# Fused transformer block on eight cores: the value matmuls of attention A issued in longer runs, with twelve probability banks

## The chip, the cores and the metric

The kernel runs on all 8 cores of one Trainium2 chip. Every core runs the same program on its own data; nothing in the program waits for another core. The metric is the device time in microseconds of the slowest core, as the median of several executions.

## What is computed

The reference is two transformer blocks on `x` of 4 sequences by 1024 tokens by 256 features. The part that matters here is the first attention, cut to its core:

```python
q, k, v = split(layernorm(x) @ w_qkv)        # 8 key heads, 4 query heads each, 8 features
c_out = softmax(q @ ck) @ cv                 # "c": 63 compressed blocks and one memory row
f_out = softmax(rope(q) @ k[selected]) @ v   # "f": the 8 blocks chosen for each query, and its own
s_out = softmax(rope(q) @ k[window]) @ v     # "w": sliding window of 64
out   = gate0 * c_out + gate1 * f_out + gate2 * s_out
x = x + out @ w_out
x = x + ffn(layernorm(x))                    # weights cut to -1, 0, +1 times their mean size
x = x + attn_b(layernorm(x)); x = x + ffn(layernorm(x))
```

## The kernel before

Each core works in stages one after the other: projections and compression (`project_a`), attention A (`attention_a`), a dense stage, attention B, a dense stage. The change touches `attention_a` and the class `Ternary`, which cuts the feed-forward weights inside that stage.

Attention A runs over 8 units (one key head with its 4 query heads each). A unit has 48 score banks, listed in `A_BANKS`: for each of four pairs of query tiles T = 0 to 3 one compressed bank "c", two window banks "w", 4T+2 fine banks "f" (an even and an odd one make a pair) and one half bank "h" for the last diagonal block. For each bank k three things are done:

- `scores(u, k)` on TensorE writes a 128 x 512 bank of scores in bf16 (L958 for "c", L965 for "w", L969 and L974 for "f", L977 and L979 for "h"). There are two PSUM banks for scores, used in turn, so `scores(u, k)` first waits until ScalarE has finished bank k-2.
- `exp_bank(u, k)` on ScalarE (L1054) takes the exponential of the bank into one of `NP` probability banks in SBUF. It waits until the values of bank k-NP are done.
- `values(u, k)` on TensorE multiplies the probabilities in f32 with the values, as four matmuls side by side on column tiles of 32 (L998 for "c", on 64 x 32 tiles; L1003 for "w"; L1008 for "f", once for each pair; L1011 for "h"). They accumulate in one of two PSUM banks. Each f32 matmul shows as two records in the trace.

The softmax's maxima are found ahead, for units later than the one whose scores are worked: a stream of other matmuls (`comp_max` L863, `importance` L873, `window_max` L884, `fine_max` L894 and L899, the output turn L924, and small turns L910, L918) fills a ring of 3 PSUM banks, and VectorE reduces each (L1130, L1133, L1137). `A_PLAN`, a table worked out from weights, says after which bank's scores each of these is issued: about 55 ring items in a unit. No stream of maxima is left for unit 7. The first stream item of the round that belongs to a new unit stands after bank 39 (`comp`, L863) and waits for the DMA that loads the compressed queries; SyncE issues that load (`load_compressed`, L168 and L171) when the maxima turned after bank 28 have been copied and bank 30 has been scored. Between the banks, ScalarE also copies outputs (L1079, L1089) and turned maxima.

TensorE executes its instructions in the order written. The loop before issues the values of bank k-2 directly behind the scores of bank k:

```python
scores(u, k)
if k >= 2 and not (A_BANKS[k - 2][1] == "f" and A_BANKS[k - 2][2] % 2 == 0):
    values(u, k - 2)
```

so that 32 of the 48 positions have a values call, nearly each between two banks of scores. The stream items of position k come behind it.

Of the kernel before, what the change touches and what calls it, by code (L numbers as in the profile page):

```python
# [42 lines left out]
FC = HID // P  # L43
# [152 lines left out]
def project_a(nc, sems, G, I, S):  # L196
# [4 lines left out]
    with ExitStack() as ctx:  # L201
# [75 lines left out]
        with nc.Block() as block:  # L277
# [357 lines left out]
A_BANKS = [(T, kind, i) for T in range(4)  # L635
           for kind, i in [("c", 0), ("w", 2 * T), ("w", 2 * T + 1)]
           + [("f", 2 * kt + gp) for kt in range(2 * T + 1) for gp in range(2)] + [("h", 2 * T + 1)]]
NBANK = len(A_BANKS)
LAST_BANK = [max(k for k, b in enumerate(A_BANKS) if b[0] == T) for T in range(4)]
LAST_C = max(k for k, b in enumerate(A_BANKS) if b[1] == "c")  # L640


A_FINE = []
for _t in range(QT):
    _keys = P * (_t + 1)
# [70 lines left out]
def attention_a(nc, sems, G, I, S):  # L716
# [4 lines left out]
    with ExitStack() as ctx:  # L721
# [7 lines left out]
        Vf = [m.sb(f"Vf{p}", [P, QT, VW]) for p in range(NBUF)]  # L729
        Va = [m.sb(f"Va{p}", [P, QT, VW]) for p in range(NBUF)]  # L730
        Vs = [m.sb(f"Vs{p}", [P, QT, VW]) for p in range(NBUF)]
        NP = 6
        probs = m.sb("A_probs", [P, NP, GRP])
        mxc = m.sb("A_max_comp", [P, GA, QT])
        mx = m.sb("A_max", [P, 2, GA, QT])
# [57 lines left out]
        with nc.Block() as block:  # L793
# [55 lines left out]
            def _(te):  # L849
# [171 lines left out]
                for u in range(UA):  # L1021

                    te.wait_ge(s_m1, 32 * (u + 1))
                    te.wait_ge(s_v, u + 1)
                    for k in range(NBANK):
                        if k == 1:
                            te.wait_ge(s_m2, 64 * (u + 1))
                        scores(u, k)

                        if k >= 2 and not (A_BANKS[k - 2][1] == "f" and A_BANKS[k - 2][2] % 2 == 0):  # L1030
                            values(u, k - 2)
                        if u == UA - 1 and k == TOTAL_AT:

                            te.wait_ge(s_xf, len(A_TURNS))
                            ternary.total(te, turned_total)
                        for at, tag, su, i in A_PLAN:
                            if at == NBANK * u + k:
                                stream(tag, su, i)
                    values(u, NBANK - 2)
                    values(u, NBANK - 1)  # L1040
                for at, tag, su, i in A_PLAN:
                    if at >= NBANK * UA:
                        stream(tag, su, i)
# [294 lines left out]
class Ternary:  # L1338
# [3 lines left out]
    def __init__(self, nc, m, G):  # L1342
        self.nc = nc
        pair = lambda name: [m.sb(f"t_{name}{i}", [P, FC * D]) for i in range(2)]
        self.raw, self.mags, self.negs = pair("raw"), pair("abs"), pair("neg")
        self.ones = m.sb("t_ones", [P, P])
        self.sums, self.mean, self.thr, self.nthr = (m.sb(f"t_{x}", [P, 2]) for x in ("sums", "mean", "thr", "nthr"))
        self.s_w, self.s_v, self.s_m = m.sem("t_loaded"), m.sem("t_steps"), m.sem("t_total")
        self.done = [G["wfc"][:].rearrange("p k h -> p (k h)"), G["wproj"][:].rearrange("p k d -> p (k d)")]

    def load(self, eng, I):

        eng.dma_start(self.raw[0][:].rearrange("p (k h) -> p k h", k=2),
                      I["w_fc"].rearrange("(k p) h -> p k h", p=P)).then_inc(self.s_w, 16)
        eng.dma_start(self.raw[1][:].rearrange("p (k d) -> p k d", k=FC),
                      I["w_proj"].rearrange("(k p) d -> p k d", p=P)).then_inc(self.s_w, 16)

    def take_sums(self, ve):

        nc, mags, raw = self.nc, self.mags, self.raw  # L1360
        nc.vector.memset(self.ones[:], 1.0).then_inc(self.s_v, 1)

        ve.wait_ge(self.s_w, 32)
        for i in range(2):
            nc.vector.scalar_tensor_tensor(out=mags[i][:], in0=raw[i][:], scalar=-1.0, in1=raw[i][:],
                                           op0=ALU.mult, op1=ALU.max).then_inc(self.s_v, 1)
        ve.wait_ge(self.s_v, 3)
        for i in range(2):
            nc.vector.reduce_sum(self.sums[:, i:i + 1], mags[i][:], AX).then_inc(self.s_v, 1)
# [6 lines left out]

    def cut(self, ve, total):

        nc, mags, negs, raw, mean, thr, nthr = self.nc, self.mags, self.negs, self.raw, self.mean, self.thr, self.nthr

        def step(n, op):

            op.then_inc(self.s_v, 1)
            ve.wait_ge(self.s_v, n)

        ve.wait_ge(self.s_m, 1)
        step(6, nc.vector.tensor_scalar(mean[:], total, 1.0 / (D * HID), 1e-5, ALU.mult, ALU.max))
        step(7, nc.vector.tensor_scalar(thr[:], mean[:], 0.7, None, ALU.mult))
        step(8, nc.vector.tensor_scalar(nthr[:], thr[:], -1.0, None, ALU.mult))
        for i in range(2):  # L1390
            nc.vector.tensor_scalar(mags[i][:], raw[i][:], thr[:, i:i + 1], mean[:, i:i + 1],
                                    ALU.is_gt, ALU.mult).then_inc(self.s_v, 1)
            nc.vector.tensor_scalar(negs[i][:], raw[i][:], nthr[:, i:i + 1], mean[:, i:i + 1],
                                    ALU.is_lt, ALU.mult).then_inc(self.s_v, 1)

        ve.wait_ge(self.s_v, 12)
        for i in range(2):
            nc.vector.tensor_tensor(self.done[i], mags[i][:], negs[i][:], ALU.subtract).then_inc(self.s_v, 1)
        ve.wait_ge(self.s_v, 14)


# [1057 lines left out]
```

## Time and profile before

| | us |
|---|---|
| median of three executions | 861.17 |
| lowest and highest | 856.4, 862.23 |
| span of the profiled execution, slowest core (core 0) | 861.8 |
| span of the fastest core in it (core 1) | 844.9 |
| TensorE busy, share of the span | 680.9, 79% |
| VectorE busy | 505.5, 59% |
| ScalarE busy | 382.6, 44% |

The page gives, for the slowest core of one execution, the busy time of each engine, then the costliest groups of instructions by line. A start in the timeline is counted from the first instruction of the span. Matmuls are pipelined: a 512-column bf16 matmul is shown with 0.38 us while the next one starts 0.22 us behind it, so the distance between two starts says what a matmul costs, and the duration does not. "128*32" is the tile of the array, rows times columns.

### The profile page before, as it was taken

The numbers are of one execution on the slowest core, as the hardware profiler recorded it, in microseconds if no ns is written. First come the engines' busy times: TensorE is split into PE (matmuls) and PEld (weight loads), VectorE is DVE, ScalarE is ACT, GpSimd is POOL, SyncE is SP. The second block draws the span as 40 slices with busy tenths as digits, with TensorE's granted clock in tenths as the row PEclk, the third lists the DMA queues.
The fourth block names the chain that finished last, engine by engine and source line by source line (L and its number), as shares of the span: only waits on it lengthen the run. The fifth ranks groups of instructions, "written<-read, shape, count | busy, mean of one in ns | idle before, by whom it ended". The sixth has DMA issues, their size and how long they took to land. (4 is left out here: it accounts for less than half of the span.)

```text
span 861.8 us, 19742 instructions; the slowest of 8 cores (844.9 to 861.8 us)
## 1 busy us (share of the span) xinstructions
PE 680.9 (79%) x6504; PEld 347.4 (40%) x6504; DVE 505.5 (59%) x1142; ACT 382.6 (44%) x712; POOL 86.6 (10%) x207
## 2 busy tenths in 40 slices
PE   3951462597998977989989999978957589998758
PEld 3421320343444423444444443336834344453246
DVE  3674684485876756668767676305453677674042
ACT  1241000264664645556656666852223026666611
POOL 0063000010110200201002011210100000000000
PEclk9975567798998989899999999989977679999989
DMA  7756285201311253013122000007001200300000
GB/s 170 169 158 145 75 182 88 56 2 46 54 39 27 39 147 50 16 47 54 44 34 48 6 3 3 2 19 166 1 0 54 70 29 2 85 1 3 1 0 25
DMA packets 28761, 46.56 MB, mean 54 GB/s; under 512 B 9977, under 2 KB 20569, under 8 KB 26489
## 3 DMA queue, kind: packets, MB, share of 16 engines
q1 hardware_dynamic: 27513, 40.26, 21.2%
q10 hardware_dynamic: 1088, 5.01, 2.6%
q8 instruction: 57, 0.93, 0.5%
q14 instruction: 39, 0.32, 0.1%
q0 software_dynamic: 64, 0.03, 0.1%
HBM read 34.82 MB, written 5.77 MB: 47 GB/s over the span
## 5 line engine op out<-in xcount | busy, mean ns | idle before, releaser
L1054 ACT ACTIVATE A_probs<-A_psum 128x512 f32<-128x512 f32 x384 | 222.7, 596 | 156.8 <-PE A_psum L969 87.3
L1137 DVE TENSOR_REDUCE A_max<-A_psum 128x1 f32<-128x512 f32 (+3 forms) x304 | 188.9, 655 | 65.4 <-PE A_psum L899 45.1
L894 PE MATMUL A_psum<-K,Q 128*128 128x512 bf16 (+3 forms) x384 | 111.9, 341 | 19.0 <-DVE A_max L1137 7.0
L969 PE MATMUL A_psum<-Q,K 128*128 128x512 bf16 x256 | 99.7, 394 | 1.0 <-ACT A_probs L1054 0.2
L2192 DVE TENSOR_REDUCE B_max<-B_psum 128x1 f32<-128x512 f32 x128 | 81.1, 684 | 24.0 <-PE B_psum L2040 23.0
L2174 ACT ACTIVATE B_probs<-B_psum 128x512 f32<-128x512 f32 x128 | 71.9, 596 | 45.4 <-PE B_psum L2040 44.6
L1008 PE MATMUL A_psum<-A_probs,Vf 128*32 128x256 f32 x1024 | 85.3, 406 | 0.0
L894 PEld LDWEIGHTS A_psum<-K,Q 128*128 128x128 bf16 x384 | 32.7, 98 | 80.8 <-issue 67.7
L863 PE MATMUL A_psum<-A_Kc,Qc 128*128 128x64 bf16 x256 | 16.6, 234 | 57.0 <-DMA Qc<-in_zero_rows 37.6
L2040 PE MATMUL B_psum<-B_Kb,B_Q 128*128 128x512 bf16 (+3 forms) x128 | 46.0, 360 | 13.9 <-PEq L1685 10.2
L1133 DVE TENSOR_REDUCE A_max<-A_psum 128x4 f32<-128x512 f32 x64 | 43.3, 686 | 18.3 <-PE A_psum L884 17.8
L2040 PE MATMUL B_psum<-B_Q,B_Kb 128*128 128x512 bf16 (+3 forms) x128 | 43.0, 343 | 6.0 <-ACT B_probs L2174 5.2
L1130 DVE TENSOR_REDUCE A_max_comp<-A_psum 128x8 f32<-128x512 f32 x32 | 20.6, 687 | 42.7 <-PE A_psum L863 42.7
L899 PE MATMUL A_psum<-A_causal_q,A_identb 128*128 128x128 bf16 (+2 forms) x176 | 44.5, 253 | 0.0
L863 PEld LDWEIGHTS A_psum<-A_Kc,Qc 128*128 128x128 bf16 x256 | 14.0, 124 | 61.2 <-issue 61.0
L2040 PE MATMUL B_psum<-B_corners,B_identb 128*128 128x32 bf16 x256 | 37.1, 183 | 0.0
L2097 PE MATMUL B_psum<-B_probs,B_V 128*32 128x512 f32 x256 | 34.1, 604 | 3.3 <-ACT B_probs L2174 3.3
L1008 PEld LDWEIGHTS A_psum<-A_probs,Vf 128*32 128x32 f32 x1024 | 20.5, 110 | 38.7 <-issue 38.2
L969 PEld LDWEIGHTS A_psum<-Q,K 128*128 128x128 bf16 x256 | 25.0, 99 | 26.7 <-issue 16.7
L884 PE MATMUL A_psum<-K,Q 128*64 128x128 bf16 x512 | 26.8, 236 | 10.4 <-DMA K<-kd 8.0
L1288 POOL TENSOR_TENSOR A_weights<-A_weights,GT 128x24 f32<-128x24 f32 x32 | 7.5, 235 | 231.6 <-DVE A_weights L1218 231.6
L1279 POOL TENSOR_TENSOR A_bias<-A_selected,A_own_bias 128x512 bf16<-128x512 f32 x8 | 10.1, 1263 | 192.8 <-DVE A_selected L1186 192.8
(275 smaller groups left out, 1063.6 us busy)
## 6 DMA issues: line engine op xcount, KB each, us to landing
Q<-qd SPq DMA_DIRECT2D x48, 128.0 KB
Q<-A_biasT SPq DMA_DIRECT2D x8, 512.0 KB, 4.5
qd<-p_split SPq DMA_DIRECT2D x4, 768.0 KB, 5.0
B_Dk<-in_b_dk SPq DMA_DIRECT2D x8, 384.0 KB
K<-kd SPq DMA_DIRECT2D x48, 48.0 KB
Qc<-qd SPq DMA_DIRECT2D x8, 192.0 KB
Qc<-in_qc_rows ACTq DMA_DIRECT2D x2, 640.0 KB, 12.4
Q<-in_zero_rows ACTq DMA_DIRECT2D x2, 640.0 KB, 14.1
```

The source lines that it names most:

```text
L863: last = nc.tensor.matmul(out[:, (GA * t + g) * NBLK:(GA * t + g + 1) * NBLK], Qc[p][:, g, row:row + P], Kc[:, u, :], start=(t == 0 and g ...
L894: last = nc.tensor.matmul(o[:, g, :], Q[p][:, 0, g0 + g, P * t:P * t + P], K[p][:, 0, PAD + lo:PAD + lo + n], start=(g == 0), stop=True, s ...
L899: last = nc.tensor.matmul(o[:, :, P * t - lo:P * t - lo + P], identb[:], caus_q[:].unsqueeze(1).broadcast_to([P, ng, P]), start=False, sto ...
L969: last = nc.tensor.matmul(out, K[p][:, 0, PAD + P * kt:PAD + P * kt + P], Q[p][:, 0, 2 * gp:2 * gp + 2, 2 * P * T:2 * P * (T + 1)], start= ...
L1008: last = nc.tensor.matmul(o[:, 0:2 * P], Vf[p][:, i // 2, :], pr2, start=False, stop=True, skip_group_check=True)
L1054: nc.scalar.activation(probs[:, k % NP, :], psum[:, SCORE_BANK + k % 2, :], ACT.Exp, scale=SCALE_A).then_inc(s_p, 1)
L1133: op = nc.vector.reduce_max(mx[:, 0, :, i], src.rearrange("p (g k) -> p g k", g=GA), AX)
L1137: op = nc.vector.reduce_max(dst, src[:, 0:ng * n].rearrange("p (g k) -> p g k", g=ng), AX)
L2040: return nc.tensor.matmul(out, stationary, moving, start=start, stop=True, skip_group_check=True)
L2097: last = nc.tensor.matmul(psum[32 * g:32 * g + 32, 5 + u % 2, :], V[p][:, kt, :], probs[:, (GB * kt + g) % NP, :], start=(kt == 0), stop=True,
L2174: nc.scalar.activation(probs[:, k % NP, :], psum[:, 3 + k % 2, :], ACT.Exp, scale=SCALE_B).then_inc(s_p, 1)
L2192: nc.vector.reduce_max(mx[:, kh, g, qt:qt + 1], src, AX).then_inc(s_rf, 1)
```

## The change

The constant `VALUE_RUN = 4` groups the banks of a unit into runs of at least four; a run ends where a "c" bank is about to begin, never between the two banks of a pair, and it ends with the last bank of each T. That makes 10 runs in a unit. The values of a whole run are issued together behind the scores of the bank that comes two behind the run's last (`VALUE_LAG = 2`): after banks 7, 12, 17, 22, 26, 31, 36, 40 and 44, and at the unit's end. Each values call keeps its own wait. `NP` goes from 6 to 12. To make room, `Ternary` no longer has buffers of its own for the raw weights and the negative part: the raw weights are loaded into the buffers of the finished ones, and the last steps work in place, with one more wait between them.

```diff
+VALUE_RUN, VALUE_LAG = 4, 2
+def value_runs():
+    runs, run = [], []
+    for k, (T, kind, i) in enumerate(A_BANKS):
+        if kind == "c" and run:
+            runs.append(run)
+            run = []
+        run.append(k)
+        left = LAST_BANK[T] - k
+        if len(run) >= VALUE_RUN and not (kind == "f" and i % 2 == 0) and left > 1:
+            runs.append(run)
+            run = []
+    return runs + [run]
+VALUE_RUNS = value_runs()
+VALUE_BANKS = [[k for k in run if not (A_BANKS[k][1] == "f" and A_BANKS[k][2] % 2 == 0)] for run in VALUE_RUNS]
+VALUES_AFTER = [[j for run, banks in zip(VALUE_RUNS, VALUE_BANKS) if run[-1] + VALUE_LAG == k for j in banks]
+                for k in range(NBANK)]
+VALUES_LAST = [j for run, banks in zip(VALUE_RUNS, VALUE_BANKS) if run[-1] + VALUE_LAG >= NBANK for j in banks]
...
-        NP = 6
+        NP = 12
...
-                        if k >= 2 and not (A_BANKS[k - 2][1] == "f" and A_BANKS[k - 2][2] % 2 == 0):
-                            values(u, k - 2)
+                        for j in VALUES_AFTER[k]:
+                            values(u, j)
...
-                    values(u, NBANK - 2)
-                    values(u, NBANK - 1)
+                    for j in VALUES_LAST:
+                        values(u, j)
...
-        self.raw, self.mags, self.negs = pair("raw"), pair("abs"), pair("neg")
+        self.mags = pair("abs")
...
-        self.done = [G["wfc"][:].rearrange("p k h -> p (k h)"), G["wproj"][:].rearrange("p k d -> p (k d)")]
+        self.raw = [G["wfc"][:].rearrange("p k h -> p (k h)"), G["wproj"][:].rearrange("p k d -> p (k d)")]
...
-            nc.vector.tensor_scalar(negs[i][:], raw[i][:], nthr[:, i:i + 1], mean[:, i:i + 1],
+        ve.wait_ge(self.s_v, 10)
+        for i in range(2):
+            nc.vector.tensor_scalar(raw[i], raw[i], nthr[:, i:i + 1], mean[:, i:i + 1],
...
-            nc.vector.tensor_tensor(self.done[i], mags[i][:], negs[i][:], ALU.subtract).then_inc(self.s_v, 1)
+            nc.vector.tensor_tensor(raw[i], mags[i][:], raw[i], ALU.subtract).then_inc(self.s_v, 1)
```

TensorE in unit 5, before, from the scores of bank 32 to the values of bank 32. L965 and L969 are scores, L998 and L1003 values, L894 stream:

```order
L965 MATMUL A_psum<-Q,K 128x256 x2
L998 MATMUL A_psum<-A_probs,A_Vc 32x256 x4
L894 MATMUL A_psum<-K,Q 128x512
L969 MATMUL A_psum<-Q,K 128x512
L1003 MATMUL A_psum<-A_probs,Vs 32x64 x4
L1003 MATMUL A_psum<-A_probs,Va 32x64 x4
L894 MATMUL A_psum<-K,Q 128x512
L969 MATMUL A_psum<-Q,K 128x512
L1003 MATMUL A_psum<-A_probs,Vs 32x64 x4
L1003 MATMUL A_psum<-A_probs,Va 32x64 x4
```

The same place in the changed kernel, from the scores of bank 33 on, where every line number of the attention is 28 higher (L997 scores, L1026, L1031 and L1036 values, L922 stream, L952 the output turn):

```order
L997 MATMUL A_psum<-Q,K 128x512
L922 MATMUL A_psum<-K,Q 128x512
L997 MATMUL A_psum<-Q,K 128x512
L922 MATMUL A_psum<-K,Q 128x512 x2
L927 MATMUL A_psum<-A_causal_q,A_identb 128x128
L997 MATMUL A_psum<-Q,K 128x512
L922 MATMUL A_psum<-K,Q 128x512
L927 MATMUL A_psum<-A_causal_q,A_identb 128x128
L952 MATMUL A_psum<-ident_f,A_out_cols 128x128 x2
L997 MATMUL A_psum<-Q,K 128x512
L1026 MATMUL A_psum<-A_probs,A_Vc 32x256 x4
L1031 MATMUL A_psum<-A_probs,Vs 32x64 x4
```

Before, each bank of scores is followed by a group of values. In the changed kernel the scores of banks 33 to 36 follow each other with stream items alone between them, and the values of banks 30, 31, 32 and 34 stand together behind bank 36.

TensorE near the end of unit 7, before, where no stream item is left (L969 scores, L1008 values of a pair):

```order
L1008 MATMUL A_psum<-A_probs,Vf 32x256 x4
L969 MATMUL A_psum<-Q,K 128x512 x2
L1008 MATMUL A_psum<-A_probs,Vf 32x256 x4
L969 MATMUL A_psum<-Q,K 128x512 x2
L1008 MATMUL A_psum<-A_probs,Vf 32x256 x4
L969 MATMUL A_psum<-Q,K 128x512 x2
```

The same place in the changed kernel (L997 scores, L1036 values), with nothing between four banks of scores:

```order
L1036 MATMUL A_psum<-A_probs,Vf 32x256 x4
L997 MATMUL A_psum<-Q,K 128x512 x4
L1036 MATMUL A_psum<-A_probs,Vf 32x256 x8
L997 MATMUL A_psum<-Q,K 128x512 x4
L1036 MATMUL A_psum<-A_probs,Vf 32x256 x8
```

Two banks of scores and one pair's values took turns before; now it is four banks of scores and then two pairs' values.

Over the eight units TensorE goes from one kind of tile to another 606 times in the old order and 357 times in the new one, counted from the first scores of unit 0 to the last output turn.

## Rows read from the trace of the kernel before

**Rows 1.** The cores: span and mean granted TensorE clock.

```profile
core 0: 861.8 us, clock 0.889
core 1: 844.9 us, clock 0.905
```

**Rows 2.** Busy time by stretch: units 1, 5, 6, 7 of attention A.

```profile
core 0: us, PE busy (x) PEld busy (x) DVE busy (x) ACT busy (x) POOL busy (x), PEclk, DMA share, GB/s
...
221.30:275.60 54.30, 50.95 (x612) 23.08 (x610) 38.59 (x93) 31.68 (x61) 7.31 (x20) 0.94 0.22 41
...
444.50:492.60 48.10, 46.95 (x570) 20.72 (x568) 35.54 (x85) 31.19 (x59) 7.32 (x20) 1.00 0.21 37
492.60:536.30 43.70, 43.16 (x478) 17.42 (x474) 31.93 (x51) 29.83 (x58) 5.15 (x17) 1.00 0.01 3
536.30:571.60 35.30, 33.73 (x392) 11.77 (x390) 8.09 (x13) 28.92 (x56) 7.32 (x19) 1.00 0.01 2
```

**Rows 3.** The page's costliest groups, attention A.

```profile
L1054 ACT ACTIVATE A_probs<-A_psum 128x512 f32<-128x512 f32 x384 | 222.7, 596 | 156.8 <-PE A_psum L969 87.3
L1137 DVE TENSOR_REDUCE A_max<-A_psum 128x1 f32<-128x512 f32 (+3 forms) x304 | 188.9, 655 | 65.4 <-PE A_psum L899 45.1
...
L1008 PE MATMUL A_psum<-A_probs,Vf 128*32 128x256 f32 x1024 | 85.3, 406 | 0.0
...
L863 PE MATMUL A_psum<-A_Kc,Qc 128*128 128x64 bf16 x256 | 16.6, 234 | 57.0 <-DMA Qc<-in_zero_rows 37.6
```

**Rows 4.** Timeline of TensorE's matmuls: start, duration, line, row*column tile, shape, count.

```profile
301.01 0.38 PE L969 MATMUL A_psum<-Q,K 128*128 128x512 bf16 x1
301.32 0.64 PE L1008 MATMUL A_psum<-A_probs,Vf 128*32 128x256 f32 x8
301.89 0.39 PE L894 MATMUL A_psum<-K,Q 128*128 128x512 bf16 x1
...
303.29 0.64 PE L1008 MATMUL A_psum<-A_probs,Vf 128*32 128x256 f32 x8
303.74 0.28 PE L918 MATMUL A_psum<-A_identb,A_maxsplit_comp 128*32 128x128 bf16 x2
```

**Rows 5.** The same timeline in unit 5, banks 33 to 36.

```profile
477.18 0.38 PE L969 MATMUL A_psum<-Q,K 128*128 128x512 bf16 x1
477.49 0.32 PE L1003 MATMUL A_psum<-A_probs,Vs 128*32 128x64 f32 x8
...
477.85 0.39 PE L894 MATMUL A_psum<-K,Q 128*128 128x512 bf16 x1
478.07 0.38 PE L969 MATMUL A_psum<-Q,K 128*128 128x512 bf16 x1
...
480.19 0.41 PE L924 MATMUL A_psum<-ident_f,A_out_cols 128*128 128x128 f32 x2 [0.30 <-DVE A_max L1137]
```

**Rows 6.** Timeline of all engines in unit 7, banks 41 to 44.

```profile
566.17 0.77 PE L969 MATMUL A_psum<-Q,K 128*128 128x512 bf16 x2
566.53 0.10 PEld L969 LDWEIGHTS A_psum<-Q,K 128*128 128x128 bf16 x1 [0.27 <-issue]
566.71 1.09 ACT L1054 ACTIVATE A_probs<-A_psum 128x512 f32<-128x512 f32 x2 [0.29 <-PE A_psum L969]
...
567.45 0.86 PE L969 MATMUL A_psum<-Q,K 128*128 128x512 bf16 x2
567.91 0.10 PEld L969 LDWEIGHTS A_psum<-Q,K 128*128 128x128 bf16 x1 [0.38 <-issue]
```

**Rows 7.** Timeline, unit 4: SyncE's loads of compressed queries.

```profile
423.74 1.97 SPq L168 DMA_DIRECT2D Qc<-qd  x3
425.75 0.35 SPq L171 DMA_DIRECT2D Qc<-in_zero_rows  x1
```

**Rows 8.** Timeline, unit 4: TensorE's first matmul that needs that load.

```profile
432.87 0.53 PE L863 MATMUL A_psum<-A_Kc,Qc 128*128 128x64 bf16 x7 [2.32 <-DMA Qc<-in_zero_rows]
```

**Rows 9.** Busy time by stretch: unit 1 on core 1, columns as in rows 2.

```profile
218.60:270.20 51.60, 48.21 (x612) 21.86 (x610) 38.44 (x93) 31.59 (x60) 7.32 (x20) 1.00 0.23 43
```

More of the change, by code:

```diff
@@ L1348, in __init__ @@
         self.s_w, self.s_v, self.s_m = m.sem("t_loaded"), m.sem("t_steps"), m.sem("t_total")
-        self.done = [G["wfc"][:].rearrange("p k h -> p (k h)"), G["wproj"][:].rearrange("p k d -> p (k d)")]
+        self.raw = [G["wfc"][:].rearrange("p k h -> p (k h)"), G["wproj"][:].rearrange("p k d -> p (k d)")]
     def load(self, eng, I):
-        eng.dma_start(self.raw[0][:].rearrange("p (k h) -> p k h", k=2),
+        eng.dma_start(self.raw[0].rearrange("p (k h) -> p k h", k=2),
                       I["w_fc"].rearrange("(k p) h -> p k h", p=P)).then_inc(self.s_w, 16)
-        eng.dma_start(self.raw[1][:].rearrange("p (k d) -> p k d", k=FC),
+        eng.dma_start(self.raw[1].rearrange("p (k d) -> p k d", k=FC),
                       I["w_proj"].rearrange("(k p) d -> p k d", p=P)).then_inc(self.s_w, 16)
@@ L1364, in take_sums @@
         for i in range(2):
-            nc.vector.scalar_tensor_tensor(out=mags[i][:], in0=raw[i][:], scalar=-1.0, in1=raw[i][:],
+            nc.vector.scalar_tensor_tensor(out=mags[i][:], in0=raw[i], scalar=-1.0, in1=raw[i],
                                            op0=ALU.mult, op1=ALU.max).then_inc(self.s_v, 1)
@@ L1377, in cut @@
     def cut(self, ve, total):
-        nc, mags, negs, raw, mean, thr, nthr = self.nc, self.mags, self.negs, self.raw, self.mean, self.thr, self.nthr
+        nc, mags, raw, mean, thr, nthr = self.nc, self.mags, self.raw, self.mean, self.thr, self.nthr
         def step(n, op):
@@ L1390, in cut @@
         for i in range(2):
-            nc.vector.tensor_scalar(mags[i][:], raw[i][:], thr[:, i:i + 1], mean[:, i:i + 1],
+            nc.vector.tensor_scalar(mags[i][:], raw[i], thr[:, i:i + 1], mean[:, i:i + 1],
                                     ALU.is_gt, ALU.mult).then_inc(self.s_v, 1)
-            nc.vector.tensor_scalar(negs[i][:], raw[i][:], nthr[:, i:i + 1], mean[:, i:i + 1],
+        ve.wait_ge(self.s_v, 10)
+        for i in range(2):
+            nc.vector.tensor_scalar(raw[i], raw[i], nthr[:, i:i + 1], mean[:, i:i + 1],
                                     ALU.is_lt, ALU.mult).then_inc(self.s_v, 1)
```

## The prediction

> **What bounds the kernel now.** I read the cores first. Core 0 is the slowest with 861.8 us, core 1 the fastest with 844.9 [rows 1]; nothing joins them, so what a stage gains on core 0 is gained by the metric. Then the stretches of attention A, unit by unit on core 0 [rows 2]. The reader is to see three regimes. Units 1 and 5 carry the full stream of maxima: TensorE is busy for 47 of 48.1 us in unit 5, VectorE for 35.5, ScalarE for 31.2. Unit 6 has less stream (43.7 us). Unit 7 has none: 35.3 us, of which ScalarE works 28.9, so there TensorE and ScalarE bound it together. Then the costliest groups [rows 3]: an exponential takes 0.60 us, a reduction of VectorE 0.66. Last the timeline, for the distances between starts.
>
> A bank of scores costs 0.22 us of TensorE (two starts of the same kind, 477.85 to 478.07, [rows 5]). From scores to values the distance is 0.31 us (301.01 to 301.32), so 0.09 go with the entry into the 128*32 tiles. A pair's values take 0.45 us where the next matmul is on 128*32 tiles too, and 0.57 where it is on 128*128 (303.29 to 303.74; 301.32 to 301.89) [rows 4], so the way out costs 0.12. In and out together: 0.21 us. The Trainium skill (TensorEngine Tiling (Array Packing), "Key Properties") says that changing the tiling mode drains the TensorE; the trace agrees, with these 0.09 and 0.12 us.
>
> The other distance that decides is the loop through ScalarE. There are two score banks, so the scores of bank k wait for the exponential of bank k-2. In unit 7 [rows 6] scores start at 566.17 and their exponential at 566.71 (0.54). Two exponentials take 1.09, so the second starts 0.49 behind the first and ends at 567.80. The weights of the next waiting scores load at 567.91 (0.11). The loop is 0.54 + 0.60 + 0.11 = 1.25 us for two banks. Before, values stood inside this loop and filled it. That is what the change takes away.
>
> **What the change does, step by step.** The rows of the order show it: banks of scores follow each other, with only stream items or nothing between.
>
> *Changes of tile.* 606 before and 357 after, 249 fewer, about 31 a unit. Each costs 0.09 to 0.12, I take 0.10: 25 us in all, 3.1 us a unit. A "c" bank's values (64*32) now stand next to others on 128*32, and the count has that in it.
>
> *The loop, units 0 to 5.* TensorE's work in unit 5 without values: 16 pairs and 4 "c" at 0.57 and 12 groups of "w" and "h" at 0.36 (477.49 to 477.85, [rows 5]) are 15.7 us; 48.1 - 15.7 = 32.4, less 31 entries of 0.09 = 29.6 us, or 1.23 us for two banks. On the mean that is just the loop of 1.25, but the stream is uneven: without values, bank 33 to 34 takes 0.22 + 0.22 = 0.44 (477.18 to 478.07 without the values), so two such banks take 0.9 and TensorE would stand 0.35. I went so through the ten stretches between runs (banks 8-12, 13-17, 18-22, 23-26, 27-31, 32-36, 37-40, 41-44, 45-47, 0-7), from the starts of the timeline: 0.45, 0.1, 0.4, 0.35, 0, 0.35, 0.55, 0.4, 0.25, 0.35, together 3.2 us. Of this some 0.5 is already waited before at a unit's seam, so 2.7 are new. At least it is 0 (if the stream fills every gap); at most about 4, when ScalarE's copies fall into the same gaps.
>
> *The ring of maxima.* During a run of values (1.0 to 2.0 us) no stream item is issued. Three ring banks hold 3 x 0.66 = 2.0 us of VectorE's work, so it rarely runs dry, and behind the run TensorE must not get more than three items ahead. VectorE has 13 us of slack in unit 5. Before, it costs TensorE 0.30 us once a unit or so (at 480.19, [rows 5]). I take 0.3 more; the bounds are 0 and 1.5.
>
> So a full unit changes by -3.1 + 2.7 + 0.3 = -0.1 us; six of them -0.6.
>
> *The wait for compressed queries.* Units 0 to 4 wait in front of bank 39's first stream item, 2.32 us in unit 4 (L863 at 432.87, loads issued until 426.10) [rows 7, 8]; seven such waits, early ones before unit 0 among them, make 37.6 us [rows 3]. That load is tied to banks 28 and 30. Between bank 30 and 39 the values done are as many as before (26 comes in, 36 goes out), with 2 runs for 7: 5 x 0.2 = 1.0 us less, but 0.35 + 0.55 of the loop lie there too. So TensorE comes to L863 as late as before, and nothing changes. Were the loop free, this wait would take back 0.9 us in each of five units.
>
> *Unit 6.* Work without values 43.7 - 15.7 - 2.8 = 25.2 us, or 1.05 for two banks, 0.2 short of the loop. There are some 19 such steps outside the runs: 3.8, with the unevenness 4.4. Change: -3.1 + 4.4 = +1.3 us (bounds +0.5 and +3).
>
> *Unit 7.* Only scores between the runs. Five banks take 2 loops, 2.50, and 0.31 to the values, 2.81. Four take 1.74 + 0.31 = 2.05, as the second exponential starts at 0.54 + 0.49, ends 0.60 later and lets the fourth scores go 0.11 behind. Three take 1.56, the eight of banks 0 to 7 4.55. Sum: 5 x 2.81 + 3 x 2.05 + 1.56 + 4.55 = 26.3. Values: 20 groups of 0.45 and 12 of about 0.25 are 12.0, ten exits 1.2, four changes behind "c" 0.4. The masks of the diagonal banks lengthen the loop by some 1.1. Together 41.0 us against 35.3: +5.7. Bounds: +3, if half of the standing is saved by the first two scores, whose exponentials run beside the values, more than I allow; +8, if the eight copies of ScalarE (0.25 each) all fall into the loop.
>
> *The rest.* With 12 probability banks an exponential waits for values 12 banks back, which are issued at most 7 banks later: never a wait. The last bank's values of each T stand where they stood, so output copies, loads and fills that hang on them are not later. `Ternary` loses no step; its one more wait and in-place work lie in unit 7, where VectorE works 8.1 of 35.3 us [rows 2], and cost nothing; uncovered it would be 0.1 us.
>
> Sum: -0.6 + 1.3 + 5.7 = +6.4 us. The profiled span 861.8 is 0.6 above the median 861.17; on the median it makes 867.6.
>
> The Trainium skill (TensorEngine Tiling (Array Packing), "PSUM Bottleneck") warns that a faster TensorE leaves the copy out of PSUM as the bottleneck. The trace bears this out for the score banks by the loop of 1.25 us. By the rule on draining alone the sum would be 25 us of gain.
>
> **The rivals.**
>
> *A, the changes of tile pay.* The stream fills the loop. Then 25 us less the 5 x 0.9 that the load takes back: about 841. For it: TensorE is busy 47 of 48.1 us. Against it: two plain banks take 0.9 where the loop is 1.25.
>
> *B, half way.* The loop costs as said in units 6 and 7, but in full units only 1.2 us instead of 3.0: 6 x -1.8 + 7 = -4 us, 857.
>
> *C, slower, by the ring.* The stream comes in bursts of five or six items at 0.6 us where VectorE takes 0.66 and its selection steps besides; the ring is full at the end of a burst, empty behind a run. It decides from where VectorE stands for more than 1 us in each of ten runs: 35.5 busy + 10 > 45 us leaves nothing for lumps. Price: 1.5 us in each of seven units, 10 us: 877. Against it: three banks of buffer outlast most runs.
>
> *D, the clock.* In unit 1 core 0 has a granted clock of 0.94 and takes 54.3 us, core 1 has 1.00 and takes 51.6 [rows 2, 9]: 2.7 us for one fall from 2.4 to 1.2 GHz behind a wait of TensorE. If the new standing of TensorE in units 6 and 7, or longer waits at L863, bring three or four more of these, the time is 877 or more. Against it: the new waits are of 0.5 us.
>
> That the change doesn't do what it says is excluded: 80 runs stand in the order for 248.
>
> **How the numbers follow.** Forecast (861 to 871) 0.50, A 0.12, B 0.12, C 0.20, D 0.06. The likeliest is 867.6. The range from 854 to 877 leaves A out and part of C and D. About 1% is what a measurement of this kernel can tell from no change: 852.6 and 869.8. Faster is A, 0.12. Slower are C and D, and the upper part of the forecast, 0.32. The rest, 0.56, is within 1%.
>
> **What would show it.** Right: unit 7 takes 40 to 42 us, units 1 to 5 stay within 1 us, TensorE is idle before L997 for pieces of 0.3 to 0.6 us, released by ScalarE's exponential. The distance from scores to values stays 0.31, in 80 places. Wrong: full units at 45 to 46 us (A); TensorE's idle time before stream items released by VectorE (C); more stretches at clock 0.5 (D); unit 7 below 38 us, which would break the loop's arithmetic.

## The result, and the profile after

The kernel before takes 858.38 us in 12 executions (845.48 to 862.23), the changed one 862.28 us in 12 (855.63 to 872.11). The ratio is 1.0091 with a 95% interval from 1.0052 to 1.013: slower by 0.9%, just inside the 1% that a measurement of this kernel can tell from no change, and on the forecast side of it. The ratio is of the executions in the faster of two states alone; the medians of all twelve differ by 3.9 us, or 0.5%.

The spans of the cores (slowest and fastest), which answer to [rows 1]:

```profile
core 1: 863.9 us, clock 0.891
...
core 4: 849.6 us, clock 0.899
```

Busy time by stretch on core 1, the slowest, for units 1, 3, 5, 6 and 7; columns as in [rows 2]:

```profile
core 1: us, PE busy (x) PEld busy (x) DVE busy (x) ACT busy (x) POOL busy (x), PEclk, DMA share, GB/s
220.30:272.30 52.00, 47.69 (x612) 23.58 (x610) 37.46 (x93) 30.86 (x60) 7.32 (x20) 0.97 0.23 43
327.20:388.30 61.10, 51.32 (x612) 24.95 (x610) 38.05 (x93) 31.00 (x61) 7.31 (x20) 0.89 0.19 36
440.40:488.50 48.10, 45.37 (x570) 21.99 (x569) 34.00 (x85) 30.32 (x59) 7.32 (x20) 1.00 0.22 37
488.50:533.60 45.10, 41.71 (x478) 18.73 (x474) 30.69 (x51) 28.76 (x58) 5.77 (x18) 1.00 0.01 3
533.60:573.90 40.30, 31.16 (x392) 12.56 (x390) 8.17 (x13) 28.23 (x56) 6.68 (x17) 1.00 0.01 2
```

Unit 5 takes 48.1 us as before. Unit 6 takes 45.1 in place of 43.7, unit 7 40.3 in place of 35.3. In unit 7 TensorE's busy time falls from 33.7 to 31.2 us and ScalarE's stays at 28, while the stretch grows by 5: both engines stand more. Unit 1 is not slower, and unit 3 is the longest with a clock of 0.89.

The same for all cores: time from a unit's first exponential to the next unit's (unit 7: to its last one's end), median over the eight cores of the profiled execution, in us.

```
                       ahead  u0    u1    u2    u3    u4    u5    u6    u7    behind  u0..u7
before                 161.7  57.8  52.4  55.1  57.7  52.7  48.2  43.6  35.3  287.8   403.6
after                  162.8  54.3  52.1  55.0  61.1  52.4  48.1  45.1  40.3  288.6   409.4
```

The stage grows by 5.8 us on the median core. Within each kernel, units 5, 6 and 7 take the same time to 0.1 us on every core; units 0 to 4 hold waits for transfers and differ by some us from core to core. The time in which the granted clock was at the lower of its two levels in units 0 to 4 is 27.7 us before and 32.4 after, on the median core.

The page's groups for the same work [rows 3]. The lines of the attention are 28 higher (exponential, reduction, values of a pair, `comp_max`):

```profile
L1082 ACT ACTIVATE A_probs<-A_psum 128x512 f32<-128x512 f32 x384 | 219.7, 596 | 164.2 <-PE A_psum L997 76.2
L1165 DVE TENSOR_REDUCE A_max<-A_psum 128x1 f32<-128x512 f32 (+3 forms) x304 | 182.9, 652 | 77.5 <-PE A_psum L927 51.1
...
L1036 PE MATMUL A_psum<-A_probs,Vf 128*32 128x256 f32 x1024 | 75.6, 404 | 0.0
...
L891 PE MATMUL A_psum<-A_Kc,Qc 128*128 128x64 bf16 x256 | 15.6, 227 | 56.9 <-DMA Qc<-in_zero_rows 35.5
```

The pair's values are busy for 75.6 us in place of 85.3: they overlap inside a run. The wait for the compressed queries is 35.5 us in place of 37.6, on the slowest core of each; 18.2 and 18.8 us of that are one wait ahead of unit 0.

TensorE's groups in unit 7 alone, after; the last number is the engine's idle time ahead of the group and what ended it:

```profile
L997 PE MATMUL A_psum<-Q,K 128*128 128x512 bf16 x32 | 11.5, 379 | 5.5 <-ACT A_probs L1082 4.4
L1036 PE MATMUL A_psum<-A_probs,Vf 128*32 128x256 f32 x128 | 8.9, 384 | 0.0
L993 PE MATMUL A_psum<-Q,K 128*128 128x256 bf16 x16 | 3.1, 274 | 2.0 <-ACT A_probs L1082 2.0
```

The same scores before:

```profile
L969 PE MATMUL A_psum<-Q,K 128*128 128x512 bf16 x32 | 12.3, 383 | 0.8 <-ACT A_probs L1054 0.2
L965 PE MATMUL A_psum<-Q,K 128*128 128x256 bf16 x16 | 3.1, 275 | 0.6 <-ACT A_probs L1054 0.6
```

After, TensorE stands 7.5 us in front of scores (L997 and L993), where it stood 1.4 us before, and what ends 6.4 us of that is the exponential of two banks earlier. The timeline of a stretch of five banks shows it; it answers to [rows 6]:

```profile
554.38 0.86 PE L997 MATMUL A_psum<-Q,K 128*128 128x512 bf16 x2 [0.68 <-ACT A_probs L1082]
...
554.84 0.10 PEld L997 LDWEIGHTS A_psum<-Q,K 128*128 128x128 bf16 x1 [0.39 <-issue]
554.91 1.09 ACT L1082 ACTIVATE A_probs<-A_psum 128x512 f32<-128x512 f32 x2 [0.18 <-PE A_psum L997]
...
555.18 1.07 PE L1036 MATMUL A_psum<-A_probs,Vf 128*32 128x256 f32 x16
...
556.18 0.39 PE L997 MATMUL A_psum<-Q,K 128*128 128x512 bf16 x1
```

TensorE stood 0.68 us before 554.38. The scores' exponential starts 0.53 behind, the next scores' weights load at 554.84. Then 16 records of two pairs go from 555.18, and the next scores start at 556.18: 1.00 us for two pairs, against the 2 x 0.45 + 0.12 of the prediction. The same view in unit 5, which answers to [rows 5]:

```profile
475.88 0.32 PE L1031 MATMUL A_psum<-A_probs,Vs 128*32 128x64 f32 x8
...
476.13 0.29 PE L1031 MATMUL A_psum<-A_probs,Vs 128*32 128x64 f32 x8
...
476.35 0.61 PE L1036 MATMUL A_psum<-A_probs,Vf 128*32 128x256 f32 x8
476.90 0.39 PE L922 MATMUL A_psum<-K,Q 128*128 128x512 bf16 x1
...
477.18 0.38 PE L997 MATMUL A_psum<-Q,K 128*128 128x512 bf16 x1
...
477.67 0.38 PE L997 MATMUL A_psum<-Q,K 128*128 128x512 bf16 x1
478.45 0.38 PE L997 MATMUL A_psum<-Q,K 128*128 128x512 bf16 x1 [0.41 <-ACT A_probs L1082]
```

Values of one "w" bank follow the last in 0.25 us and go over to a pair in 0.22 without the way in and out; the pair with its exit takes 0.55. Then three banks of scores stand at 477.18, 477.67 and 478.45: the third waits for the exponential of the first, 1.27 us after it started.

### The profile page after: what moved, and what is told of

Its sections match the earlier page's. It is cut to its first block and busy times, and to the rows that moved or that the text cites. A ratio compares the mean times of both kernels' runs of the same rounds, so it can differ in the third digit from the quotient of the medians.

```text
span 863.9 us, 19737 instructions; the slowest of 8 cores (849.6 to 863.9 us)
## 1 busy us (share of the span) xinstructions
PE 664.9 (77%) x6504; PEld 355.6 (41%) x6504; DVE 499.2 (58%) x1142; ACT 377.3 (44%) x712; POOL 86.6 (10%) x207
## 5 line engine op out<-in xcount | busy, mean ns | idle before, releaser
L1082 ACT ACTIVATE A_probs<-A_psum 128x512 f32<-128x512 f32 x384 | 219.7, 596 | 164.2 <-PE A_psum L997 76.2
L1165 DVE TENSOR_REDUCE A_max<-A_psum 128x1 f32<-128x512 f32 (+3 forms) x304 | 182.9, 652 | 77.5 <-PE A_psum L927 51.1
L922 PE MATMUL A_psum<-K,Q 128*128 128x512 bf16 (+3 forms) x384 | 111.3, 339 | 14.8 <-DVE A_max L1165 7.2
L997 PE MATMUL A_psum<-Q,K 128*128 128x512 bf16 x256 | 97.7, 388 | 14.2 <-ACT A_probs L1082 11.9
L2204 ACT ACTIVATE B_probs<-B_psum 128x512 f32<-128x512 f32 x128 | 72.1, 596 | 45.1 <-PE B_psum L2070 44.2
L1036 PE MATMUL A_psum<-A_probs,Vf 128*32 128x256 f32 x1024 | 75.6, 404 | 0.0
L922 PEld LDWEIGHTS A_psum<-K,Q 128*128 128x128 bf16 x384 | 34.8, 99 | 68.3 <-issue 54.3
L891 PE MATMUL A_psum<-A_Kc,Qc 128*128 128x64 bf16 x256 | 15.6, 227 | 56.9 <-DMA Qc<-in_zero_rows 35.5
L997 PEld LDWEIGHTS A_psum<-Q,K 128*128 128x128 bf16 x256 | 24.9, 98 | 49.9 <-issue 41.1
L927 PE MATMUL A_psum<-A_causal_q,A_identb 128*128 128x128 bf16 (+2 forms) x176 | 44.2, 251 | 0.0
L891 PEld LDWEIGHTS A_psum<-A_Kc,Qc 128*128 128x128 bf16 x256 | 13.1, 119 | 60.7 <-issue 59.9
L2127 PE MATMUL B_psum<-B_probs,B_V 128*32 128x512 f32 x256 | 34.1, 604 | 3.4 <-ACT B_probs L2204 3.4
L1036 PEld LDWEIGHTS A_psum<-A_probs,Vf 128*32 128x32 f32 x1024 | 27.0, 113 | 22.0 <-issue 14.2
L1246 DVE RECIPROCAL A_weights<-A_out_rows 128x24 f32<-128x24 f32 x32 | 9.4, 294 | 35.5 <-ACT A_out_rows L1117 35.5
```

What stands on the lines that cost most here:

```text
L891: last = nc.tensor.matmul(out[:, (GA * t + g) * NBLK:(GA * t + g + 1) * NBLK], Qc[p][:, g, row:row + P], Kc[:, u, :], start=(t == 0 and g ...
L922: last = nc.tensor.matmul(o[:, g, :], Q[p][:, 0, g0 + g, P * t:P * t + P], K[p][:, 0, PAD + lo:PAD + lo + n], start=(g == 0), stop=True, s ...
L927: last = nc.tensor.matmul(o[:, :, P * t - lo:P * t - lo + P], identb[:], caus_q[:].unsqueeze(1).broadcast_to([P, ng, P]), start=False, sto ...
L997: last = nc.tensor.matmul(out, K[p][:, 0, PAD + P * kt:PAD + P * kt + P], Q[p][:, 0, 2 * gp:2 * gp + 2, 2 * P * T:2 * P * (T + 1)], start= ...
L1036: last = nc.tensor.matmul(o[:, 0:2 * P], Vf[p][:, i // 2, :], pr2, start=False, stop=True, skip_group_check=True)
L1082: nc.scalar.activation(probs[:, k % NP, :], psum[:, SCORE_BANK + k % 2, :], ACT.Exp, scale=SCALE_A).then_inc(s_p, 1)
```

## The experiments

All ran beside the kernel before, in three groups at different times, and its median moved from 858.4 to 855.7 and 856.0 us between them; so runs of different groups are compared by their ratios or by the units. Two theories stood at first: the loop (TensorE waits for ScalarE through two score banks once the values no longer stand in between) and the rest of the change (probability banks, in-place weights). The drain of the array, the ring of maxima and the load of the compressed queries came in by the sizes they would have.

**The old order in units 6 and 7.**

```diff
-                        for j in VALUES_AFTER[k]:
+                        old = [k - 2] if k >= 2 and any(k - 2 in banks for banks in VALUE_BANKS) else []
+                        for j in old if u >= RUNS_UNTIL else VALUES_AFTER[k]:   # RUNS_UNTIL = 6
                             values(u, j)
-                    for j in VALUES_LAST:
+                    for j in [NBANK - 2, NBANK - 1] if u >= RUNS_UNTIL else VALUES_LAST:
```

> The changed kernel with the old order of values in units 6 and 7, runs in units 0 to 5. Loop theory (two banks of scores in a row wait for the exponential, 1.25 us for two banks): unit 6 goes back to 43.6 us, unit 7 to 35.3, units 1 to 5 stay as in the changed kernel; 6.5 us less than the changed kernel, within 0.3% of the kernel before. Rest theory (the twelve banks or the in-place weights cost): units 6 and 7 stay at 45.1 and 40.3.

Measured: 861.5 us, ratio 0.998 (0.9926 to 1.0035). Units 5, 6 and 7 on the slowest core:

```profile
439.70:495.70 56.00, 47.83 (x571) 22.95 (x569) 34.42 (x85) 30.30 (x60) 7.32 (x20) 0.94 0.19 32
495.70:539.30 43.60, 43.06 (x477) 17.42 (x474) 31.96 (x51) 29.81 (x57) 5.11 (x17) 1.00 0.01 3
539.30:574.60 35.30, 33.88 (x392) 11.78 (x390) 8.18 (x13) 28.93 (x56) 7.35 (x19) 1.00 0.01 2
```

Units 6 and 7 are back at 43.6 and 35.3 us, and that is the evidence of this run. The time is that of the kernel before, as expected, but not for the reason expected: the eight units together take 408.4 us on the median core of the profiled execution, only 1.0 less than in the changed kernel, since unit 5 now takes 56.0. That is not the order of its values, which are those of the changed kernel. TensorE stands there for 5.5 us in the middle of a group, with nothing to wait for:

```profile
456.90 0.42 PE L1032 MATMUL A_psum<-A_probs,Va 128*32 128x64 f32 x2 [5.47 <-issue]
```

The same kind of wait is in unit 2, and the one in unit 3 is gone (unit medians 61.7 and 53.2). The last section has what TensorE waits for there.

**The rest of the change alone.** The same code with `RUNS_UNTIL = 0`: the old order everywhere, twelve probability banks and in-place weights.

> The old order in all units; only the twelve probability banks and the in-place weights of the change are left. Loop theory: every unit as before (48.2, 43.6, 35.3 us in units 5 to 7), time within 0.3% of before. Rest theory: unit 7 over 37 us. If unit 3 of all cores takes 61 us here too, its 3 us come from something else than the runs.

Measured: 856.31 us, ratio 0.995 (0.9905 to 0.9995). Units 3, 6 and 7:

```profile
330.30:381.70 51.40, 48.17 (x612) 21.87 (x610) 38.49 (x93) 31.46 (x60) 7.32 (x20) 1.00 0.23 43
483.20:526.80 43.60, 43.06 (x477) 17.41 (x474) 31.96 (x51) 29.82 (x57) 5.11 (x17) 1.00 0.01 3
526.80:562.10 35.30, 33.88 (x392) 11.78 (x390) 8.18 (x13) 28.93 (x56) 7.36 (x19) 1.00 0.01 2
```

Units 5 to 7 are those of before to 0.1 us, so the rest costs nothing there. Unit 3 takes 51.4 here (median 53.0, against 57.7 before), and the wait in it is gone on all cores. The kernel before has the same order of values and has that wait, so the order does not decide it; it is also about what the 0.5% in the time is worth.

**A third score bank.**

```diff
-                    wait(te, s_p, n - 1)
-                    out = psum[:, SCORE_BANK + k % 2, :]
+                    wait(te, s_p, n - 2)
+                    out = psum[:, SCORE_BANKS[k % 3], :]          # (3, 4, 6)
...
-                    acc = psum[:, ACC_BANK + T % 2, :]
+                    acc = psum[:, ACC_BANK, 2 * P * (T % 2):2 * P * (T % 2 + 1)]
```

and the same banks in `exp_bank` and `take_cols`.

> The changed kernel with a third PSUM bank for scores: the two output accumulators share one bank, so the scores of bank k wait for the exponential of bank k-3 only. Loop theory: two loops less in five banks; unit 7 falls from 40.3 to 33 to 34 us, unit 6 from 45.1 to 40 to 42, units 1 to 5 by 1.5 to 2.5 us each as far as the ring allows; 16 to 25 us less than the changed kernel, 2% faster than before. Ring theory (VectorE's three banks bound the full units): unit 7 falls, units 1 to 5 stay within 0.5 us. Drain theory: nothing changes, since the tiles do not.

Measured: 846.03 us, ratio 0.9843 (0.9755 to 0.993). Units 5, 6 and 7 on core 7:

```profile
432.80:478.70 45.90, 44.10 (x571) 21.90 (x570) 33.94 (x85) 29.66 (x60) 7.32 (x20) 1.00 0.23 39
478.70:520.50 41.80, 40.01 (x475) 18.71 (x474) 30.60 (x51) 27.98 (x57) 4.70 (x15) 1.00 0.01 3
520.50:555.20 34.70, 30.05 (x392) 12.43 (x392) 8.18 (x13) 26.82 (x56) 7.76 (x20) 1.00 0.01 2
```

Unit 7 falls from 40.3 to 34.7, unit 6 from 45.1 to 41.9, unit 5 from 48.1 to 45.9, with the same tiles, values and runs. The stretch of four banks shows how (TensorE, unit 7):

```profile
537.58 0.82 PE L997 MATMUL A_psum<-Q,K 128*128 128x512 bf16 x3
538.86 0.38 PE L997 MATMUL A_psum<-Q,K 128*128 128x512 bf16 x1 [0.46 <-ACT A_probs L1082]
539.17 1.07 PE L1036 MATMUL A_psum<-A_probs,Vf 128*32 128x256 f32 x16
```

Three scores go back to back from 537.58, and the fourth waits for the first's exponential, 1.28 us later; before, the third did. Unit 5 gains 2.2 us, so the ring did not hold it at the changed kernel's speed. It begins to now: no piece of idle time in unit 5 is ended by an exponential any more, and the pieces that VectorE ends come to 1.8 us in place of 0.8. Units 1 and 2 gain 0.8 and 0.3 us on the median core only, since the wait at L891 takes part back. Unit 7 came out 0.7 above what was expected; the wait of the last scores before a run, 0.46 us, stood in no term of the expectation.

**Runs of eight banks.** `VALUE_RUN, VALUE_LAG = 8, 2`.

> The changed kernel with runs of eight banks or more, 6 runs a unit in place of 10. Drain theory: 4 runs less, 0.8 us less in each unit. Loop theory: more banks stand in a row, so unit 7 goes up by 1 to 2.5 us to 41.5 to 43, unit 6 by 0.5 to 1.5; units 1 to 5 go up by 0.5 to 2 us, since in the longer runs of values (up to 2.5 us) VectorE runs dry as well. Slower than the changed kernel by 3 to 12 us.

Measured: 876.82 us, ratio 1.0187 (1.0088 to 1.0286). Units 1, 5, 6 and 7 on core 0:

```profile
225.60:280.50 54.90, 47.40 (x608) 24.30 (x610) 37.47 (x92) 30.69 (x60) 7.32 (x20) 0.94 0.23 40
454.60:502.40 47.80, 44.60 (x567) 22.28 (x570) 33.78 (x82) 30.30 (x60) 7.32 (x20) 1.00 0.23 37
502.40:547.70 45.30, 41.34 (x472) 19.17 (x474) 30.88 (x51) 28.73 (x58) 6.09 (x19) 1.00 0.01 3
547.70:588.20 40.50, 30.64 (x376) 12.54 (x378) 8.17 (x13) 28.14 (x56) 6.38 (x16) 1.00 0.01 2
```

By the ratios it is 1.0%, some 8 us, slower than the changed kernel, which is inside what was expected; the place is not. Units 5 to 7 hardly move (-0.3, +0.2, +0.3 us): four exits and entries less pay for the longer loop nearly in full. I had the loop longer than that. The 9 us sit in units 0 to 4: 3.8, 2.9, 2.5 and 2.4 us more in units 0, 1, 2 and 4, and 1.4 less in unit 3. TensorE waits there for the compressed queries, 6.3 us longer in the five units together (15.1 to 21.4 on the median core):

```profile
266.18 0.53 PE L891 MATMUL A_psum<-A_Kc,Qc 128*128 128x64 bf16 x7 [3.83 <-DMA Qc<-in_zero_rows]
```

3.83 us in front of L891, where it was 2.04 in unit 1 of the changed kernel:

```profile
260.69 0.54 PE L891 MATMUL A_psum<-A_Kc,Qc 128*128 128x64 bf16 x10 [2.04 <-DMA Qc<-in_zero_rows]
```

The run of banks 30 to 38 now stands behind bank 40. Its values no longer cover the load, which begins at bank 30, and they still have to be done after it.

**Three score banks in the old order.** The kernel before with the third bank; since both accumulators share one bank, the output is copied two banks earlier and the next accumulation waits for that.

```diff
-                        wait(te, s_oc, 4 * u + T - 1)
+                        wait(te, s_oc, 4 * u + T)
...
-                plan += [(NBANK * u + LAST_BANK[T] + 4, "cols", u, T) for u in range(UA) for T in range(4)]
+                plan += [(NBANK * u + LAST_BANK[T] + 2, "cols", u, T) for u in range(UA) for T in range(4)]
```

> The kernel before with three score banks (both accumulators in one bank, the copy of the output two banks earlier so that the next accumulation can start). Loop theory: the values stand between the scores and fill the loop already, so the third bank gives little: unit 7 between 33.5 and 35.5 us, unit 6 43.6, full units within 0.5 us; 0 to 3 us faster than before. If a third bank gave as much here as in the changed kernel (unit 6 at 42), the gain of e3_three_score_banks would not be that of runs with a longer loop, but of the bank alone.

Measured: 869.11 us in four executions (852.52 to 882.12), too spread for a ratio; the kernel before took 855.69 beside it. The units can be compared. Units 5 to 7 take 49.6, 44.2 and 35.5 us, 1.4, 0.6 and 0.2 more than before. The edit brought a wait of its own: the values of a "c" bank stand until the output is copied, 0.26 to 1.11 us each time.

```profile
540.22 0.42 PE L998 MATMUL A_psum<-A_probs,A_Vc 64*32 64x256 f32 x4 [1.11 <-ACT A_out_cols L1079]
```

So the old order gains nothing by the bank in this form; how much it would gain without that wait (five such waits in unit 7 make 2.8 us) stays open.

**Three banks and a lag of three.** The third-bank kernel with `VALUE_LAG = 3`.

> e3_three_score_banks with the values three banks behind their run's last in place of two. Loop theory: with three banks the scores of bank k no longer prove the exponential of bank k-2, so with a lag of two TensorE waits for it at the head of a run (0.46 us each in unit 7); with a lag of three that is gone: unit 7 between 32 and 34 us in place of 34.7, unit 6 within 0.7 us below 41.9, full units equal. 1 to 3 us less.

Measured: 843.83 us, ratio 0.9905 (0.9858 to 0.9952). Unit 7 takes 34.1 in place of 34.7, a little above the 32 to 34 expected; unit 6 takes 42.3, 0.4 more, against what was expected. Nor is the time 1 to 3 us less: the ratio is 0.6% above that of the third-bank kernel, with intervals that overlap. Waits with nothing to wait for are in units 2 and 5 here (medians 60.9 and 52.5 us).

**The compressed queries earlier.** The third-bank kernel with the turn of the compressed maxima after fewer ring items, so that SyncE is free when bank 30 is scored.

```diff
-TURN_AT, TURN_APART, AHEAD, AHEAD_FIRST = 18, 7, 9, 5
+TURN_AT, TURN_APART, AHEAD, AHEAD_FIRST = 18, 4, 9, 5
```

> e3_three_score_banks with the turn of the compressed maxima three ring items earlier (before it SyncE sends the load of compressed queries only some 2 us after bank 30 is scored). Load theory: TensorE's waits at L891 in units 0 to 4 (2.7 to 5.9 us in e3_three_score_banks) shrink by 1 to 2 us each, 5 to 9 us in all. If they stay, bank 30 alone or the transfer sets the load.

Measured: 829.22 us, ratio 0.9703 (0.9643 to 0.9762), the fastest of all. Units 1, 5, 6 and 7 on core 0, and the wait in unit 1:

```profile
216.90:267.80 50.90, 46.74 (x612) 23.61 (x610) 37.46 (x93) 30.42 (x61) 7.35 (x20) 0.97 0.22 43
418.30:464.20 45.90, 44.10 (x570) 21.87 (x568) 33.87 (x85) 29.58 (x59) 7.36 (x20) 1.00 0.24 39
464.20:506.10 41.90, 40.02 (x477) 18.61 (x474) 30.58 (x51) 28.00 (x58) 4.75 (x16) 1.00 0.01 3
506.10:540.80 34.70, 30.09 (x392) 12.48 (x392) 8.18 (x13) 26.86 (x56) 7.76 (x20) 1.00 0.01 2
```

```profile
256.09 0.39 PE L891 MATMUL A_psum<-A_Kc,Qc 128*128 128x64 bf16 x8 [2.35 <-DMA Qc<-in_zero_rows]
```

Units 5 to 7 are those of the third-bank kernel. Units 0 to 4 make together 16 us less than there (sums of the units' medians: 251.7 against 267.9), twice what was expected. The waits at L891 are 1.6, 2.4, 4.2, 1.5 and 1.4 us on core 0; in the third-bank kernel they were 3.0, 2.7, 5.6, 4.1 and 2.8. That is 7 us, as expected. A part of the rest is unit 3, which had a wait without a visible cause on five of eight cores there and on none here. The other part, which the expectation did not have, is the clock: on the median core TensorE was at the lower of its two levels for 29.0 us of units 0 to 4 there and for 6.8 us here, and with half the clock 22 us less of that are worth up to 11 us (an estimate).

The same edit alone on the changed kernel and on the kernel before:

> The changed kernel (two score banks) with the turn of the compressed maxima three ring items earlier. Load theory: the waits at L891 (2.0 to 4.8 us in the changed kernel) shrink by 1 to 2 us in units 0 to 4; units 5 to 7 stay at 48.1, 45.1 and 40.3 us; 5 to 9 us less than the changed kernel. If the time falls by 17 us as in e7_three_banks_early_turn, the third bank has no part in it.

Measured: 849.08 us, ratio 0.9951 (0.9905 to 0.9997), 1.4% or some 12 us less than the changed kernel by the ratios, again more than the 5 to 9 expected. Units 5 to 7 stay at 48.2, 45.1 and 40.3. The waits at L891 in units 0 to 4 fall from 15.1 to 8.6 us on the median core, the time at the lower clock from 32.4 to 11.9. With the third bank the earlier turn gave 1.4% as well (0.9843 to 0.9703), so the two edits add up, and the third bank has no part in this gain.

> The kernel before with the same earlier turn. Load theory: the waits at L863 (2.1 to 6.1 us) shrink by 1 to 2 us in units 0 to 4, units 5 to 7 stay at 48.2, 43.6 and 35.3 us, 5 to 9 us faster than before. It then beats e9_runs_early_turn by the 6.5 us that units 6 and 7 cost, up to 3 us either way for the wait in unit 3 that moves with the program.

Measured: 840.51 us, ratio 0.9837 (0.9769 to 0.9906), 15 us less than the kernel before's runs beside it. Units 5 to 7: 54.9 (a wait of 4.8 us without a visible cause in it), 43.6 and 35.3. The waits for the compressed queries fall from 15.9 to 5.7 us, the time at the lower clock from 27.7 to 8.5. It beats the runs with the same edit by 8.6 us (medians of four and of ten executions). Units 6 and 7 are 6.5 us shorter here. The two stages as a whole are equal in the profiled executions (393.2 and 393.9), but the one here is the longest of its four, 849.7 us where the others take 838.3 to 841.1, and it has such waits in two units, the other in one.

**The loads of a unit spread.** The changed kernel, each of the 12 large transfers of `load_unit` behind one more bank of scores.

```diff
+        pace()                        # sp.wait_ge(s_st, NBANK * (u - NBUF + 1) + transfers issued so far)
         sp.dma_start(U["Q"][DA * row:DA * row + DA].rearrange("r z g t -> r z (g t)"),
```

> The changed kernel with the 12 large transfers of a unit's operands sent one bank of scores apart in place of all at the unit's start; nothing else. Theory that TensorE's wait of 4.7 us in unit 3 (at L1026, with nothing that the profile shows to wait for) is one for its own instructions, whose packet stands behind those transfers: the wait is gone on all cores, unit 3 falls from 61 to 56 us, time 4 to 5 us less than the changed kernel. Rival: it is the place in the program; then it stays or turns up in another unit.

Measured: 865.0 us, ratio 1.0089 (1.0043 to 1.0135). Unit 3 falls on the median core from 61.1 to 56.4 us, to 53.0 to 54.9 on four cores and to 57.8 to 60.8 on the others. On the slowest core the wait is 3.6 us, where it was 4.7 in the changed kernel:

```profile
344.07 1.06 PE L1034 MATMUL A_psum<-A_probs,A_Vc 64*32 64x256 f32 x2 [3.60 <-issue]
```

```profile
343.07 1.05 PE L1026 MATMUL A_psum<-A_probs,A_Vc 64*32 64x256 f32 x2 [4.70 <-issue]
```

Four of eight cores no longer have the wait. But other edits that leave these transfers alone moved or removed it as well, so this run does not show that the transfers cause it, and the time did not fall.

## Why the prediction was right

The forecast was 867.6 us on the median of three known then, +6.4 us or +0.7%; measured is +0.9% (0.5 to 1.3), and +5.8 us in the stage on the median core of the profiled executions. The path was the one forecast, the loop in units 6 and 7. Some of the terms were off, and cancelled.

- *Changes of tile* (0.21 us in and out together). The price holds: two pairs in a run take 1.00 us (555.18 to 556.18). The sum for a full unit, 3.1 us, does not quite (see below): TensorE's busy time falls by 2.5 us in unit 7 and by 1.6 in unit 5. The drain is saved; it is not what decides. The Trainium skill (TensorEngine Tiling (Array Packing), "Key Properties") has a drain at each change of the tiling mode; the runs agree, at 0.14 us less for two pairs in one run than for two alone (1.00 against 2 x 0.57).
- *The loop in unit 7* (+5.7 us, to 41.0). Measured +5.0, to 40.3. The mechanism is shown from two sides: the old order in units 6 and 7 takes it back to 35.3, a third score bank to 34.7. The term was 0.7 too large.
- *Unit 6* (+1.3). Measured +1.4.
- *Full units* (-0.1 us each: -3.1 for tiles, +2.7 for the loop, +0.3 for the ring). Unit 5, where no wait for a load disturbs, measures -0.1. But the terms are smaller than forecast. The exponential ends six pieces of idle time there, 1.7 us together; each stand is longer than its piece by the 0.16 that the last matmul is shown beyond the next one's start, which makes 2.7 us. Before, it was two pieces of 0.55 us together, 0.9 with the same addition. So 1.8 us are new, and the third bank gives 2.2 back, where the prediction had 2.7. The ring's part is 0.2, by TensorE's idle time that VectorE ends (0.6 to 0.8 us). That leaves, as an estimate, 2.1 to 2.5 us for the tiles in place of 3.1. The two large terms were each some 0.5 to 1 us too big, with opposite signs, and if the other full units are like this one it was so in six: that this part of the sum came out is luck in part.
- *The compressed queries* (as late as before). In the profiled unit 1 the wait is 2.04 us against 2.6 on the same core before; all seven make 35.5 in place of 37.6 us [rows 3]. Nearly so: over units 0 to 4 it is 15.1 in place of 15.9 us on the median core. The warning beside it, that a faster TensorE is held there, is borne out by the third bank, with which these waits are 18.1 us.
- *The rest of the change* (0). Holds for units 5 to 7, by its run alone.

What the prediction did not have is the wait without a visible cause (the last section has what it is for). Unit 3 is 3.4 us longer after on the median core, against the sign "units 1 to 5 stay within 1 us": that wait is 5.0 us in place of 3.3 (medians), and the clock of the unit 0.89 in place of 0.94. Unit 0 is 3.5 us shorter; by chance they cancel. Without them the sum of units 1, 2 and 4 to 7 is +5.7 us. So the near hit of the total rests in part on two terms of units 0 and 3 that I had at zero. Part of unit 0 belongs to the one execution that was profiled before: on four of its cores the clock was 0.85 to 0.88 there and the unit took 59.1 to 64.5 us, on the others 54.5 to 56.5 at 0.94 to 0.97. I did no experiment on unit 0.

The first two rivals (the drain pays, 841; half way, 857) fall with unit 5, which by them would be some 3.1 or 1.8 us shorter. The third (the ring) falls with the third bank, which makes full units faster with the same ring. The fourth (the clock): units 5 to 7 run at 1.00 before and after, and units 0 to 4 are at the lower clock for 4.7 us more, not the three or four further falls that it needed; in the run with the old order everywhere that time was 20.5 us, so it moves between kernels by more than this.

## What to carry to other kernels

Grouping like matmuls saves the way in and out of a tile (0.21 us here), but work that stands between two waits on another engine is cover, and the group takes it away. Add up the loop first (scores, exponential, way back: 1.25 us for two banks) and compare it with what is left between them; if it is longer, give the loop another buffer before regrouping. Here runs and a third bank together gave 1.6%, and an earlier load behind them another 1.4%, where the runs alone cost 0.9%. The earlier load alone, one constant changed in the kernel before, gave 1.6% too. A transfer that starts at a fixed bank needs the values in front of its first user, or TensorE stands there instead; and a shorter wait there gave back more than its own length, since TensorE then spent less time at the lower clock.

## What the runs showed of the hardware that was not expected

TensorE stands for 1.0 to 6.5 us, mostly 3 to 5, in the middle of a group with nothing that the view shows to wait for, some 10 to 18 us into a unit. It is unit 3 before and after, with the third bank in either order, with runs of eight, with the loads spread, and with the early turn on the changed kernel, on four to eight cores; units 2 and 5 with the old order in units 6 and 7, with a lag of three, and with the early turn on the kernel before, on all eight; with the rest alone it is on two single cores, with the third bank and the early turn on one. Before, after and with runs of eight, one core has it in unit 0 as well, 6 to 8 us into it. It moves with the program's text, not with the order of the values.

What TensorE waits for can be seen in the packets of the queue of kind "instruction" that carries 16 KB each. In the twelve profiled executions there are 100 such stands of over 1 us in attention A, and every one of them ends 1.3 to 2.0 us after such a packet has ended. On the slowest core of the changed kernel the packet goes from 340.4 to 341.7, and the matmul at 343.07 follows. These packets come some 10 us apart, so by chance about one stand in fourteen would lie so (an estimate). At 97 of the stands the packet starts 13.5 to 20.5 us after the one before, where half of the stage's others start within 9.8 us and 95% within 14.1 (the other three stands are in unit 0, behind the first such packet of the stage). It is the start that is late: the packet itself takes 1.2 to 1.9 us. So TensorE waits here for its own instructions. Why they come late is not shown. A unit's loads are going at that time, but some packets are as late without a stand (15.9 and 17.0 us in the two kernels that hardly have one), and spreading the loads removed it on four cores only.

Where all eight cores have this wait, the unit is 4.7 to 7.9 us longer, by the median over the cores, than the same unit without it in the nearest other kernel (57.7 against 53.0, 61.1 against 53.2). That is as much as most edits here are worth, so two orders of this kernel can't be compared to better than that by their total time alone; the units without such a wait, mostly 5 to 7, equal to 0.1 us on eight cores, can.
